# Output projection of an attention layer: fp32 products replaced by three 16-bit products of high and low parts, and four tiles given other steps

### What is the reference?

```python
# x: (4, 1024, 128), 16 heads of 64, the first 32 dimensions of a head rotated
def _L0_attn_ref(queries, Wq, Wkv, Wout, bout):
    q = queries @ Wq
    k, v = jnp.split(queries @ Wkv, 2, axis=-1)
    q, k, v = (split_heads(q), split_heads(k), split_heads(v))
    q, k = (_rope(q), _rope(k))
    sim = jnp.einsum('bhid,bhjd->bhij', q, k) * SCALE
    attn = jax.nn.softmax(sim, axis=-1)
    out = jnp.einsum('bhij,bhjd->bhid', attn, v)
    out = out.transpose(0, 2, 1, 3).reshape(b, n, HEADS * DIM_HEAD)
    return out @ Wout + bout
...
x = x + _L0_attn_ref(_layernorm(x), ...)
x = x + _L0_ffn_ref(_layernorm(x), ...)      # low-rank feed-forward: 128 -> 32 -> 512, gelu, 512 -> 32 -> 128
```

### What was edited?

Wout is scaled by 16 and split once, at the start, into a high and a low fp16 part (WOP). In each pair of heads ACT makes a high fp16 copy OH of the normalised output (HIGH_AT), POOL subtracts it for the low part OL (LOW_AT), and an out tile is twelve fp16 matmuls in place of four fp32 ones. DVE's addition to X divides by 16 as it adds. One V tile goes from step 17 to 18, and the out tiles from 18, 22, 28, 30 to 21, 22, 29, 30. Tiles of the first and the last iteration move too. The last pair of all stays in fp32.

```diff
-V_AT = {16: (1, 0), 17: (1, 1), 24: (0, 0), 26: (0, 1)}
+V_AT = {16: (1, 0), 18: (1, 1), 24: (0, 0), 26: (0, 1)}
...
-OUT_AT = {18: (1, 0), 22: (1, 1), 28: (0, 0), 30: (0, 1)}
+HIGH_AT = {17: 1, 26: 0}
+LOW_AT = {18: 1, 27: 0}
+OUT_AT = {21: (1, 0), 22: (1, 1), 29: (0, 0), 30: (0, 1)}
...
-TURN_X0_AT = (6, 18, 21, 22, 25, 27)
+TURN_X0_AT = (6, 17, 21, 22, 25, 27)
...
-DOWN_AT = (19, 21, 23, 24, 26, 29)
+DOWN_AT = (19, 23, 24, 26, 27, 28)
...
         def out_tile(e, q, parity, pair, z, bank):
-            e.wait_ge(normed, q + 1)
+            e.wait_ge(out_lo, q + 1)
             for j in range(4):
-                mm = e.matmul(bank[:, j * P:(j + 1) * P], OS[:, parity, z, j * P:(j + 1) * P], WO[:, pair, :],
-                              start=True, stop=True)
+                tokens = slice(j * P, (j + 1) * P)
+                for n, (o, w) in enumerate(((OH, 0), (OL, 0), (OH, 1))):
+                    mm = e.matmul(bank[:, tokens], o[:, z, tokens], WOP[:, w, pair, :], start=(n == 0), stop=(n == 2))
             mm.then_inc(tile_made, 1)
...
+        def act_out_high(e, q, parity):
+            e.wait_ge(normed, q + 1)
+            wait(e, added, 2 * q)
+            e.activation(OH[:, :, :], OS[:, parity, :, :], ACT.Copy).then_inc(out_hi, 1)
...
             act_tiles(e, it, t)
+            if t in HIGH_AT and not (it.first and HIGH_AT[t]):
+                act_out_high(e, it.pair(HIGH_AT[t]), HIGH_AT[t])
...
-                    dve_add(e, X[:, bass.ds(b * KT + z * 4, 4), :], bank)
+                    xs = X[:, bass.ds(b * KT + z * 4, 4), :]
+                    e.scalar_tensor_tensor(xs, bank.rearrange("p (t d) -> p t d", d=D), 1.0 / WSCALE, xs, ALU.mult,
+                                           ALU.add).then_inc(added, 1)
...
+        def pool_out_low(e, q, parity):
+            e.wait_ge(out_hi, q + 1)
+            e.tensor_tensor(OL[:, :, :], OS[:, parity, :, :], OH[:, :, :], ALU.subtract).then_inc(out_lo, 1)
...
         def pool_step(e, it, t):
+            if t in LOW_AT and not (it.first and LOW_AT[t]):
+                pool_out_low(e, it.pair(LOW_AT[t]), LOW_AT[t])
...
+            act.wait_ge(wo_in, 32)
+            act.activation(WO_RAW, WO_RAW, ACT.Copy, scale=WSCALE).then_inc(wo_scaled, 1)
+            act.wait_ge(wo_scaled, 1)
+            act.activation(WOP[:, 0, :, :], WO_RAW, ACT.Copy).then_inc(wo_hi, 1)
             act_max(act, 0, 0)
```

More of the change, by code:

```diff
@@ L126, in build @@
         WV = sb("WV", [P, 2, HEADS * DH], F16)
-        WO = sb("WO", [P, HEADS // 2, D], F32)
+        WO_LAST = sb("WO_LAST", [P, D], F32)
         ROPE = sb("ROPE", [P, 2, N], F32)
@@ L162, in build @@
         OS = sb("OS", [P, 2, 2, HALF], F32)
+        WOP = sb("WOP", [P, 2, HEADS // 2, D], F16)
+        OH = sb("OH", [P, 2, HALF], F16)
+        OL = sb("OL", [P, 2, HALF], F16)
         MX = sb("MX", [P, 2, KT], F32)
@@ L184, in build @@
         TB = [T[:, :], S[:, 512:1024]]
+        WO_RAW = SUM[:, 0, :].rearrange("p (c n) -> p c n", n=D)
         EARLY_T = [[PF[:, 2 + n, k * 512:(k + 1) * 512] for k in range(2)] for n in range(4)]
@@ L210, in build @@
         inverse_spread, stored = sem("inverse_spread"), sem("stored")
+        wo_scaled = sem("wo_scaled")
+        wo_hi, wo_lo, out_hi, out_lo = (sem(n) for n in ("wo_hi", "wo_lo", "out_hi", "out_lo"))
         powers_set = sem("powers_set")
@@ L804, in _ @@
                 sp.dma_start(V2[r * RANK:(r + 1) * RANK, :], v2_d).then_inc(small_in, 16)
-            sp.dma_start(WO[:, :, :], wout_d.rearrange("(c p) n -> p c n", p=P)).then_inc(wo_in, 16)
+            sp.dma_start(WO_RAW, wout_d.rearrange("(c p) n -> p c n", p=P)).then_inc(wo_in, 16)
+            sp.dma_start(WO_LAST[:, :], wout_d[(HEADS // 2 - 1) * P:HEADS // 2 * P, :]).then_inc(wo_in, 16)
             sp.wait_ge(set_up, 3)
@@ L838, in _ @@
             pool.wait_ge(small_in, SMALL)
+            pool.wait_ge(wo_hi, 1)
+            pool.tensor_tensor(WOP[:, 1, :, :], WO_RAW, WOP[:, 0, :, :], ALU.subtract).then_inc(wo_lo, 1)
             for c in range(PRE_CHUNKS):
@@ L960, in body @@
                     if it.first and OUT_AT.get(t) == (0, 0):
-                        e.wait_ge(wo_in, 16)
+                        e.wait_ge(wo_lo, 1)
                     pe_step(e, it, t)
@@ L1051, in _ @@
             for z in range(2):
-                out_tile(pe, PAIRS - 1, 1, HEADS // 2 - 1, z, TB[z])
+                pe.wait_ge(normed, PAIRS)
+                for j in range(4):
+                    mm = pe.matmul(TB[z][:, j * P:(j + 1) * P], OS[:, 1, z, j * P:(j + 1) * P],
+                                   WO_LAST[:, :], start=True, stop=True)
+                mm.then_inc(tile_made, 1)
             for c in range(1, EARLY - 1):
```

### Where does the old version spend its time?

The page is one execution under the profiler, slowest core; times in us unless marked ns, Lnnn a source line. Parts: engine busy times, 40 slices in busy tenths (PEclk is TensorE's granted clock), DMA queues, the critical chain, the costliest instruction groups (busy, mean ns, idle before and its releaser), DMA issues.

```text
span 1433.0 us, 25611 instructions
## 1 busy us (share of the span) xinstructions
PE 1376.5 (96%) x7313; PEld 501.8 (35%) x7313; DVE 1171.0 (82%) x1318; ACT 788.7 (55%) x1511; POOL 975.7 (68%) x489
## 2 busy tenths in 40 slices
PE   3789999999999999999999999999999999999897
PEld 1223233333324333332433333342333334233334
DVE  6878888888788888878888888888888887889944
ACT  3345555555565555555555555555555555555555
POOL 4596866768486677858677685858668684865741
PEclk9799999999999999999999999999999999999999
DMA  6304131221403122230312222031312204131001
GB/s 186 64 1 87 33 83 22 59 59 31 86 17 81 24 58 58 47 72 15 81 37 62 41 59 59 15 81 37 78 25 59 59 19 86 29 81 23 16 16 59
DMA packets 72258, 75.47 MB, mean 53 GB/s; under 512 B 36036, under 2 KB 37576, under 8 KB 72104
## 3 DMA queue, kind: packets, MB, share of 16 engines
q1 hardware_dynamic: 71944, 74.56, 23.3%
q10 hardware_dynamic: 288, 0.59, 0.1%
HBM read 22.04 MB, written 2.35 MB: 17 GB/s over the span
## 4 chain that ended last, share of the span: by engine, by line
PE 49%; issue 22%; POOL 18%; DVE 7%; ACT 2%; DMA 1%; POOLq 1%; ACTq 0%; DVEq 0%
PE O L398 17%; PE S L386 9%; PE S L387 8%; POOL SA L696 7%; POOL T L666 5%; PE M L409 5%; PE TILE L316 3%; PE TILE L340 3%; DVE MX L616 3%; POOL YR L669 3%; POOL STAGE L683 3%; ACT PF L523 1%; PE TILE L332 1%; PE TILE L322 1%; DVE ST L267 1%
## 5 line engine op out<-in xcount | busy, mean ns | idle before, releaser
L696 POOL TENSOR_TENSOR SA<-PF 128x1024 f32<-128x1024 f32 x254 | 656.4, 2591 | 363.6 <-DVE SUM L623 304.8
L523 ACT ACTIVATE PF<-S 128x512 f32<-128x512 f32 x1024 | 556.1, 597 | 439.0 <-PE S L387 437.4
L616 DVE TENSOR_REDUCE MX<-M 128x1 f32<-128x1024 f32 x510 | 599.8, 1217 | 160.2 <-PE M L409 159.3
L398 PE MATMUL O<-PF,V 128*64 128x512 f32 x2048 | 496.5, 606 | 0.0
L386 PE MATMUL S<-QK 128*128 128x512 f16 x1024 | 393.4, 384 | 9.1 <-ACT PF L523 9.1
L387 PE MATMUL S<-QK 128*128 128x512 f16 x1024 | 389.6, 380 | 0.0
L626 DVE TENSOR_TENSOR SUM<-SUM,SA 128x1024 f32<-128x1024 f32 x126 | 229.6, 1822 | 7.1 <-POOL SA L696 6.0
L398 PEld LDWEIGHTS O<-PF,V 128*64 128x64 f32 x2048 | 124.4, 136 | 249.6 <-issue 173.4
L386 PEld LDWEIGHTS S<-QK 128*128 128x128 f16 x1024 | 99.2, 97 | 262.6 <-ACT PF L523 113.3
L409 PE MATMUL M<-QK 64*128 64x512 f16 x1020 | 161.8, 394 | 5.8 <-DVE MX L616 5.2
L505 ACT ACTIVATE OS<-O 64x512 f32<-64x512 f32 x128 | 75.7, 591 | 83.3 <-PE O L398 82.6
(11 more groups left out here) (118 smaller groups left out, 745.2 us busy)
## 6 DMA issues: line engine op xcount, KB each, us to landing
QK<-STAGE SPq DMA_DIRECT2D x128, 256.0 KB, 3.9
QK<-STAGE SPq DMA_DIRECT2D x128, 128.0 KB, 3.1
RB<-den SPq DMA_DIRECT2D x124, 128.0 KB, 3.0
X<-in_L_attn_queries SPq DMA_DIRECT2D x4, 512.0 KB, 10.7
QK<-MN SPq DMA_DIRECT2D x128, 1.0 KB, 2.0
out<-X SPq DMA_DIRECT2D x8, 256.0 KB, 2.0
RT<-DS SPq DMA_DIRECT2D x124, 2.0 KB, 1.7
WRAW<-in_L_attn_Wkv SPq DMA_DIRECT2D x2, 512.0 KB, 8.0
```

The lines of the kernel that those rows point to most:

```text
L398: mm = e.matmul(O[DH * z:DH * z + DH, :], V[:, h, kt * DH:(kt + 1) * DH], PF[:, t % SLOTS, z * HALF:(z + 1) * HALF], start=(kt == 0), stop ...
L523: e.activation(PF[:, t % SLOTS, z * HALF:(z + 1) * HALF], S[:, z * HALF:(z + 1) * HALF], ACT.Exp, scale=EXP_SCALE).then_inc(exped, 1)
L616: e.tensor_reduce(MX[:, place % 2, q:q + 1], bank, AX, ALU.max).then_inc(max_read, 1)
L696: e.tensor_tensor(SA[:, (t // 2) % 2, :], PF[:, t % SLOTS, :], PF[:, t % SLOTS + 1, :], ALU.add).then_inc(two_summed, 1)
```

### What were the times without the change?

| what | before |
|---|---|
| time, median of 3 runs | 1434.36 us (1433.41 to 1434.37) |
| profiled execution: its own time / its span | 1434.8 us / 1433.0 us |
| mean granted TensorE clock | 0.988 |
| PE busy | 1376.5 us (96%) |
| DVE busy | 1171.0 us (82%) |
| POOL busy | 975.7 us (68%) |
| ACT busy | 788.7 us (55%) |

### What happened to the run time?

Run time stayed within half a per cent, down by 0.15%.

The changed kernel takes 1431.72 us (median of 22 runs; the kernel before 1434.11 us, 22 runs), a ratio of 0.9985 with a 95% interval of 0.9978 to 0.9991: faster, by 2.4 us. The forecast was 7.5 us, three times as much; the 0.15% measured lie in the band of within 0.2%, to which it gave a chance of 0.11. One of the 22 runs took 2715.69 us, which nothing on record explains; it is left out of the ratio, and the others took 1430.28 to 1434.42 us.

The account below looks back on a forecast made before the run. The prediction took PE to bound the middle of the kernel and summed -13.6 + 8.5 - 5.4 + 3 = -7.5 us to 1427 us, range 1419 to 1436 us.

Parts of the forecast that it names:

- PE bounds the middle: Middle of the kernel: PE is 96% busy and hardly stops, so the length of its stream in one iteration counts.
- The product: Out tiles in the loop: twelve fp16 matmuls take 0.67 us instead of 0.89, saving 13.6 us over 62 tiles.
- The hole in step 28: Step 28, left without a tile: PE waits 0.55 us for ACT's exponentials; fifteen or sixteen give back about 8.5 us.
- The V tile out of step 17: Step 17: its V tile held PE 1.03 us instead of 0.67, probably awaiting its bank; moving it returns 5.4 us.
- The tiles in odd steps: Out tiles in steps 21 and 29: may wait for denominators or sums to be read; 0.1 us each, 3 us.
- ACT and POOL have room: Per pair: ACT's 1.2 us copy and POOL's 2.6 us subtraction fit; low part about 2 us before its tile.
- The strongest way to slower: Each of 31 pairs: POOL, behind with its sums, delivers the low part late; 0.8 us waiting each, 25 us, 1452 us.

### Why was the forecast right in direction and three times too large?

**The main cause, as measured.** The forecast was 7.5 us, 2.4 us were measured. Twelve 16-bit matmuls in place of the four fp32 products save PE 0.22 us a tile, 0.88 us in each middle iteration. The new steps of the tiles take 0.41 us of that back, and in the last iteration they and ACT's high copy hang on a late normalisation, which makes it 4.6 us longer. With the product changed and all tiles left in their old steps (the low part left out) the kernel took 1423.08 us; with the tiles moved and the product left in fp32 it took 1449.84 us; with both, 1431.72 us; before, 1434.11 us. The gain of the product went into the steps that its low part asked for.

**PE bounds the middle. Right,** though the 96% given for it is the share of the whole span; in the middle iterations PE was busy for 1154.4 of 1156.7 us.

**The product: 0.22 us a tile, 13.6 us in all. Right in the middle.** A tile takes 0.67 us for 0.89, and with only the product changed a middle iteration fell from 82.62 to 81.74 us; the whole kernel gained 10.2 us by it. The Trainium skill's page "TensorE: Matmul & The Clock Gate" gives (Part 1, "Wait — 56ns, not 53.3ns?") 55.6 ns from start to start of matmuls with 128 columns at full clock; the trace agrees, 0.67 us / 12 = 55.8 ns.

**The hole in step 28: 0.55 us an iteration. Right.** The pair of steps 28 and 29 takes 5.49 us. A pair without a tile and without a hole would take 4.93 - 0.67 = 4.26 us, the tile in step 29 adds 0.67, and 0.56 us is left. With V and out tiles moved so that no even step was empty and step 29 was the only odd one with a V or out tile, the iteration took 81.50 us instead of 82.15 and the kernel 1422.93 us.

**The V tile out of step 17: 0.36 us back. Right in size, its reason seen only in part.** Its pair went from 5.96 to 4.93 us, 1.03 us, of which 0.67 us only moved to another step. The reason given was a wait for the bank. Measured against another tile of twelve matmuls in an odd step, 0.08 us of the 0.36 lay before its first matmul, where such a wait would stand, and 0.28 us between its matmuls; whether they follow from the same wait was not tried.

**The tiles in odd steps: 0.1 us each. Small misses either way.** The pair 20 and 21 rose by 0.88 us for a tile of 0.67, so 0.21 us; the pair 28 and 29 shows none, beyond the hole. In all the terms give -0.88 + 0.55 - 0.36 + 0.2 = -0.49 us an iteration, and -0.47 us was measured.

**ACT and POOL have room, and the low part comes about 2 us early. True in the middle, false in the last iteration, and this is the step that failed.** In the middle the trace lists no wait of PE for the low part or a tile's reader (the low part was ready 0.56 us before the tile of step 29 and about 3 us before that of step 21; 2 us were forecast). But the sum took every iteration to be a middle one: it multiplied the terms by fifteen or sixteen, and put at nothing what the moved tiles and ACT's copy would wait for in the last. There the normalised output comes late. From the start of step 20 to the end of DVE's normalisation it took 20.6 us, in a middle iteration 17.4 us, while PE came to step 27 after 17.9 and 17.6 us. Of these 3.2 us the normalisation itself makes 1.8 (3.04 us instead of 1.21, begun while POOL was adding); the rest comes from the reciprocal, 2.0 us later behind another tile's read. No run took either away by itself. It was nearly as late in the kernel before (19.8 us), where it held nothing up. So the normalised output was there only at 1369.35 us, when PE had made the scores of step 27. Three things hang on it, and the change had put all three right behind it: the reader of the tile of step 26, with a new tile behind it in step 27; ACT's high copy in step 26, with the exponentials behind it; and the low part. The iteration grew from 83.6 to 88.2 us, 4.45 us of it in step 27. With only the moves made it grew to 87.5 us, all of it at full clock, with only the product and the high copy to 84.8 us; with the tile of step 27 alone taken away the other two stepped in (86.7 us, and no gain in the median time); with all three put later it fell to 83.4 us (1.6 us of that came back in the tail, where one tile now stood), and the kernel to 1428.03 us. Those 3.7 us, with the 2.4 us measured, make 6.1 of the 7.5 us forecast.

That a reader stands behind an instruction that waits is a matter of order: the Trainium skill's page "PSUM — Partial Sum Buffer" ("Engine vs sequencer instructions") calls the queues of ScalarE, VectorE and GpSimd strict FIFO, and the trace agrees: DVE's read of the tile, whose input was there at about 1367.6 us, began 0.03 us after the normalisation ended.

**The strongest way to slower: POOL's low part late in each pair. Not so.** Only the last iteration of one experiment showed such a wait (1.2 us).

**What is not settled.** Between the two profiled runs the start, the first iteration and the tail differ by -1.0, +1.0 and -1.6 us. The start took 48.4 to 48.8 us in all five kernels with the 16-bit product and 49.6 and 49.7 us in the two with fp32, so this 1 us goes with the product. The two tails run alike to 0.01 us up to 35.3 us behind the scores of the last step; behind that, from 1423.6 us on, the kernel before spent 3.4 us at the lower clock, the changed one none. With the moves alone, in fp32, the tail took 47.7 us too, so the 1.6 us are the clock's and not the product's. The first iteration took 94.8, 94.3 and 93.9 us in three kernels that have the same steps and the same product in it, at granted clocks of 0.94, 0.95 and 0.95, and 93.8 us before at 0.95. Why the stretches at the lower clock fell where they did is open, so of the 2.4 us measured about 1 us either way has no cause shown.

### What carries over to other kernels?

Price a cheaper operation together with the slots it must move to: an instruction in a slot where the engine would wait anyway costs next to nothing, the same one elsewhere costs its full length and leaves a hole behind. Where a loop's last iteration is peeled and holds other work, read that iteration by itself: an engine that works in order can come to the same instruction later there, and beside another neighbour, and whatever was placed "just in time" in the others is then too early. When one wait is taken away, list what else hangs on the same event before expecting its time back.

### What did the runs show of the hardware?

A wait of PE may cost more than its length. In the changed kernel a wait of 2.35 us was followed by 3.4 us at the lower clock (granted 0.51), in which the values of one pair of steps took 3.18 instead of 1.94 us. But the same wait need not be followed by it: with only the moves made it was 2.3 us long, the clock stayed full, and step 27 took 6.09 us instead of 7.34. And for a tile of step 10 of the last iteration PE waited 3.09 us in both kernels; 3.4 us at the lower clock came right after it in the changed kernel (from 1323.7 us) and did not in the one before. There it cost nothing: steps 11 and 12 together took 6.51 us in both, since DVE was what PE waited for anyway. The Trainium skill's page "TensorE: Matmul & The Clock Gate" (Part 1, "What's actually happening") says that what the gate watches runs free of the program, so that one kernel measures differently from run to run; the two traces here, with one wait and two outcomes, agree.

What DVE and POOL took depended on each other. In each of the seven kernels traced 30 of the 31 normalisations in the loop (128x1024, fp32) began while POOL did nothing, and took 1.21 to 1.23 us. The one in the last iteration began while POOL had been in an instruction for 1.0 to 1.7 us; it took 2.3 to 3.3 us, and in all seven it ended 1.08 or 1.09 us after that instruction of POOL had ended. The other way round, an addition of POOL that began 0.15 us after a normalisation of 1.21 us took 3.27 us, where the one before it had taken 2.36. POOL's subtraction took 2.1 to 3.2 us for the same shape.
